# Work between two attentions moved to other engines and reordered

### Which function is being tuned?

```python
x = x + attn_a(layernorm(x), ...)   # 16 heads of 64, rotary and Fourier terms, softmax over 512 tokens
x = x + ffn(layernorm(x), ...)      # 128 -> 512, exact gelu, 512 -> 128, weights binarized
x = x + attn_b(layernorm(x), ...)   # 16 heads of 8 in chunks of 128, plus attention to the chunks' means
x = x + ffn(layernorm(x), ...)

def _binarize(w):
    alpha = jnp.mean(jnp.abs(w), axis=1, keepdims=True)
    return alpha * jnp.sign(w)      # forward value

# attn_a
qkv = x @ w_qkv.T
q = q * cos + rotate_half(q) * sin + fenc   # k likewise
attn = softmax(einsum('bhid,bhjd->bhij', q, k) * scale)
out = einsum('bhij,bhjd->bhid', attn, v) -> (b, n, 1024)
return out @ w_out.T + b_out
```

### Which lines change?

Three things: the constants (hi and lo parts of the second attention's weights, biases, alpha) are made on GpSimd after its last step of the first attention, and the alpha and value-bias rows are multiplied in the first step; the last pair has a step of its own, where output sums of pairs 4 and 5 are made early; and half 0 is put ahead of half 1 in the work between the attentions.

```diff
+    def pool_constants(self, pool, made):
+        pool.wait_ge(self.later_in, self.LATER)
+        for raw, hi, _, scale in self.to_split:
+            pool.tensor_scalar(hi, raw, scale, None, ALU.mult).then_inc(made, 1)
+            pool.tensor_scalar(raw, raw, scale, None, ALU.mult).then_inc(made, 1)
+        pool.tensor_scalar(wb["qk_bias"][:], self.bias_raw[:], BSCALE, None, ALU.mult).then_inc(made, 1)
+        for n, (raw, hi, lo, _) in enumerate(self.to_split):
+            pool.wait_ge(made, 2 * n + 2)
+            pool.tensor_tensor(lo, raw, hi, ALU.subtract).then_inc(made, 1)
+        pool.wait_ge(self.alpha_reduced, 1)
+        pool.tensor_scalar(wf["alpha1"][:], wf["alpha1"][:], 1.0 / DIM, None, ALU.mult).then_inc(made, 1)
...
+    def act_rows(self, act):
+        act.wait_ge(self.bv_projected, 1)
+        act.wait_ge(self.alpha_summed, 1)
+        act.activation(self.rows_copy[:], self.rows, ACT.Copy).then_inc(self.rows_copied, 1)
+    def pool_rows(self, pool):
+        pool.wait_ge(self.rows_copied, 1)
+        alpha = self.rows_copy[:, P:2 * P].unsqueeze(1).to_broadcast([P, HT, DIM])
+        pool.tensor_tensor(self.wf["w2"][:], alpha, self.wf["w2"][:], ALU.mult).then_inc(self.rows_set, 1)
+        pool.tensor_tensor(self.added_rows[:], self.rows_copy[:, 0:P], self.bo_rows[:], ALU.add).then_inc(self.rows_set, 1)
...
+        def project_out_ahead(g):
+            pe.wait_ge(sum_copied, g.sums())
+            pe.wait_ge(ot_copied, g.number - 1)
+            sums = [(t, a) for t in (0, 1) for a in (SUMMED, SUMMED + 1)] + [(TILES - 1, a) for a in range(SUMMED)]
+            for n, (t, a) in enumerate(sums):
+                to = side[:, min(t, 2) * P:(min(t, 2) + 1) * P]
+                done = pe.matmul(to, ot[:, a, t * P:(t + 1) * P], wo[:, a, :], start=(n == 0),
+                                 stop=(n == len(sums) - 1), skip_group_check=True)
...
         def finish():
-            last = at(STEPS - 1)
-            last_output(0, range(SUMMED, STEPS - 1))
-            turn_last(0)
+            g, last = at(STEPS - 2), at(STEPS - 1)
+            turn_half(last, 0)
+            turn_half(g, 1)
+            last_output(0, range(SUMMED + 2, STEPS - 1))
+            last_output(0, range(STEPS - 1, STEPS))
             values(last, 2)
-            last_output(0, range(STEPS - 1, STEPS))
+            last_output(1, range(SUMMED, SUMMED + 2))
             values(last, 3)
-            last_output(1, range(SUMMED, STEPS - 1))
-            turn_last(1)
+            last_output(1, range(SUMMED + 2, STEPS - 1))
             f1.norm.pe_turn(pe, 0)
-            last_output(1, range(STEPS - 1, STEPS))
+            turn_half(last, 1)
             fill(banks[:, 5, :], 2)
             f1.pe_expand(pe, 0)
+            last_output(1, range(STEPS - 1, STEPS))
             fill(banks[:, 5, :], 2)
...
             score(g, 3)
+            pe.wait_ge(sin_steps[1], 3)
+            between.pe_value_bias(pe)
+            between.pe_alpha(pe, prep.signs_ready)
             unscored(g, 2)
...
+        def last_step():
+            last, g = at(STEPS - 2), at(STEPS - 1)
+            by_heads(g, 0)
+            values(last, 2)
+            project_out_ahead(g)
+            by_heads(g, 1)
+            values(last, 3)
+            turn_half(last, 0)
+            by_heads(g, 2)
+            values(g, 0)
+            values(g, 1)
+            by_heads(g, 3)
...
+        run(pool, step)
+        between.pool_rows(pool)
+        prep.pool_constants(pool, between.made)
+        add_out_ahead(at(STEPS - 1))
         between.pool_tables(pool)
...
                 if u == 0 and not nxt.there():
-                    between.dve_scale_second(dve)
-                    between.dve_rows(dve)
+                    prep.dve_alpha(dve)
...
-            if g.at(6):
-                for n in range(3):
-                    prep.dve_other_lo(dve, n)
-                prep.dve_alpha(dve)
-                between.dve_widen(dve)
+            if not nxt.there():
+                normalise(g, 0)
             probs_lo(g, 2)
...
+        copy_last()
+        dve.wait_ge(x_added, STEPS - SUMMED + 1)
         add_last(0)
         f1.norm.dve_moments(dve, 0)
+        probs_lo(at(STEPS - 1), 3)
+        f1.norm.dve_apply(dve, 0)
         normalise(at(STEPS - 1), 1)
-        f1.norm.dve_apply(dve, 0)
         f1.norm.dve_lo(dve, 0)
...
         def begin():            # PE
+            between.wait_for_constants(pe)
+            pe.wait_ge(between.rows_set, 2)
             f1.pe_contract(pe, 0, range(0, 3))
             f1.norm.pe_turn(pe, 1)
             f1.pe_contract(pe, 0, range(3, HT))
             fill(bank[5], 2)
             f1.pe_expand(pe, 1)
-            fill(bank[5], 2)
+            norm.pe_turn(pe, 0)
             f1.pe_contract(pe, 1, range(0, 3))
-            norm.pe_turn(pe, 0)
+            project_qk(0)
             f1.pe_contract(pe, 1, range(3, HT))
-            fill(bank[5], 3)
-            project_qk(0)
             fill(bank[5], 3)
...
         def begin():            # ACT
             f1.norm.act_hi(act, 1)
-            f1.act_gelu(act, 1)
+            f1.act_gelu(act, 1, range(0, 2))
             norm.act_hi(act, 0)
-            act.activation(warm[:], ident[:, 0:1], ACT.Exp)
+            f1.act_gelu(act, 1, range(2, HT))
             round_qk(0)
             copy_item(0, 0)
             copy_item(0, 2)
             norm.act_hi(act, 1)
             value_columns(0)
+            act.activation(warm[:], ident[:, 0:1], ACT.Exp)
...
         def begin():            # DVE
-            f1.norm.dve_lo(dve, 1)
+            between.wait_for_constants(dve)
             f1.dve_sum(dve, 0)
             dve.wait_ge(f1.summed, 1)
             norm.dve_moments(dve, 0)
+            f1.norm.dve_lo(dve, 1)
             norm.dve_apply(dve, 0)
             norm.dve_lo(dve, 0)
+            split_qk(0)
             f1.dve_sum(dve, 1)
             dve.wait_ge(f1.summed, 2)
             norm.dve_moments(dve, 1)
-            split_qk(0)
+            copy_item(0, 1)
+            copy_item(0, 3)
             norm.dve_apply(dve, 1)
             mean_x(0)
-            copy_item(0, 1)
-            copy_item(0, 3)
+            maxima(0)
             norm.dve_lo(dve, 1)
-            maxima(0)
+            maxima(1)
             mean_x(1)
-            maxima(1)
```

More of the change, by code:

```diff
@@ L344, in __init__ @@
         self.added_rows = s.sb("added_rows", [P, DIM], F32)
-        self.bv_out = banks[:, 7, 0:P]
-        self.alpha = banks[:, 7, P:2 * P]
+        self.rows = banks[:, 6, 0:2 * P]
+        self.bv_out, self.alpha = self.rows[:, 0:P], self.rows[:, P:2 * P]
+        self.rows_copy = s.sb("rows_copy", [P, 2 * P], F32)
         self.bias_in = s.sem("bias_in")
@@ L349, in __init__ @@
         self.bv_projected = s.sem("bv_projected")
-        self.rows_added = s.sem("rows_added")
         self.alpha_summed = s.sem("alpha_summed")
-        self.alpha_taken = s.sem("alpha_taken")
+        self.rows_copied = s.sem("rows_copied")
+        self.rows_set = s.sem("rows_set")
+        self.made = s.sem("made")
         self.zeroed = s.sem("zeroed")
@@ L373, in pe_value_bias, with pool_widen, wait_for_constants @@
         pe.matmul(self.bv_out, self.bv_wide[:], self.wb["o"][:], start=True, stop=True).then_inc(self.bv_projected, 1)
[L375 to L390, removed]
+    def pool_widen(self, pool, later_in, later):
+        pool.wait_ge(self.bias_in, 32)
+        pool.wait_ge(later_in, later)
+        pool.tensor_scalar(self.bv_wide[:], self.bv[:].to_broadcast([P, P]), 2.0, None, ALU.mult).then_inc(self.widened, 1)
+    def wait_for_constants(self, eng):
+        eng.wait_ge(self.made, 11)
+    def act_rows(self, act):
[7 more added lines that the diff above has]
+        pool.tensor_tensor(self.added_rows[:], self.rows_copy[:, 0:P], self.bo_rows[:], ALU.add).then_inc(self.rows_set, 1)
     def pool_tables(self, pool):
@@ L473, in first_attention @@
     last_added = s.sem("last_added")
+    last_copied = s.sem("last_copied")
     consts_set = s.sem("consts_set")
@@ L522, in output_columns, with turned_half @@
         return slice(t * P, (t + 1) * P)
+    def turned_half(g, half):
+        if g.ahead(1).there():
+            return side[:, 2 * half * P:2 * (half + 1) * P]
+        return (banks[:, 1, 0:2 * P], side[:, 0:2 * P])[half]
     def rotate(eng, which, g):
@@ L704, in values @@
                     pe.wait_ge(sin_steps[1], 3)
+                    pe.wait_ge(between.rows_copied, 1)
             pe.wait_ge(pt_split, 4 * g.number + u + 1)
@@ L721, in turn_out @@
             pe.wait_ge(heads_ready, 2 * p + 2)
[L722 to L725, removed]
+            pe.wait_ge(v_copied, p + 2)
             for t in range(TILES):
@@ L730, in project_out @@
         def project_out(g):
-            pe.wait_ge(ot_copied, g.number if g.ahead(1).there() else g.number - 1)
-            if not g.ahead(1).there():
-                pe.wait_ge(sum_copied, g.sums())
+            pe.wait_ge(ot_copied, g.number)
```

(111 more changed lines are left out.)

32 lines of the change are left out of this document (4 added, 28 removed).

### Where does the old version spend its time?

How to read it: one execution, slowest core, us unless ns; L and a number is a source line. 1 busy time by engine, 2 the same in 40 slices (tenths; PEclk the granted TensorE clock), 3 DMA queues, 4 the chain that set the end, 5 groups by cost and what they waited for, 6 DMA issues and landing times.

```text
span 185.4 us, 6402 instructions; the slowest of 8 cores (177.6 to 185.4 us)
## 1 busy us (share of the span) xinstructions
PE 164.4 (89%) x2637; PEld 117.6 (63%) x2637; DVE 150.8 (81%) x277; ACT 130.8 (71%) x210; POOL 97.2 (52%) x102
## 2 busy tenths in 40 slices
PE   7896659899898897989999999899987999997774
PEld 7533327586575674766877787787745556664564
DVE  3889999899999999999999999565599556587432
ACT  3327875899997997999999958745674344454483
POOL 0356597889999889889999270014210301003320
PEclk9999988999999999999999999999998555899999
DMA  4999022031230220220300000000000000000001
GB/s 108 257 309 273 11 57 61 13 76 34 47 75 0 60 60 0 60 62 14 88 19 4 5 0 4 4 0 0 4 0 4 0 0 5 0 4 0 4 0 57
DMA packets 6308, 8.24 MB, mean 44 GB/s; under 512 B 1734, under 2 KB 3559, under 8 KB 6280
## 3 DMA queue, kind: packets, MB, share of 16 engines
q1 hardware_dynamic: 6136, 7.57, 15.9%
q10 hardware_dynamic: 144, 0.26, 0.4%
HBM read 4.42 MB, written 0.26 MB: 25 GB/s over the span
## 4 chain that ended last, share of the span: by engine, by line
PE 38%; DVE 31%; issue 13%; ACT 12%; POOL 3%; DMA 2%; DVEq 0%; ACTq 0%; POOLq 0%
DVE ah_neg_max L1112 11%; DVE ah_pt_lo L1120 8%; ACT m_banks L870 4%; PE m_banks L1279 4%; PE m_banks L1549 3%; PE m_banks L1574 3%; PE m_banks L1560 3%; PE m_banks L670 3%; ACT ah_pt_hi L879 2%; DVE ah_cos_part L1081 2%; DMA m_x_all<-in_x 2%; PE m_banks L653 2%; PE m_banks L712 1%; PE m_banks L756 1%; PE m_banks L73 1%
## 5 line engine op out<-in xcount | busy, mean ns | idle before, releaser
L1120 DVE TENSOR_TENSOR ah_pt_lo<-m_banks,ah_pt_hi 128x1024 f16<-128x1024 f32 x32 | 38.9, 1217 | 2.2 <-ACT ah_pt_hi L879 2.2
L1112 DVE TENSOR_REDUCE ah_neg_max<-m_banks 128x2 bf16<-128x1024 f32 x32 | 38.9, 1214 | 0.2
L870 ACT ACTIVATE m_banks<-m_banks 128x1024 f32<-128x1024 f32 x32 | 32.6, 1020 | 7.0 <-PE m_banks L653 7.0
L879 ACT ACTIVATE ah_pt_hi<-m_banks 128x1024 f16<-128x1024 f32 x32 | 32.8, 1025 | 0.9
L712 PE MATMUL m_banks<-ah_v_hi,ah_pt_hi 128*128 128x65 f16 x256 | 27.2, 196 | 0.6 <-DVE ah_heads_out L1129 0.2
L712 PEld LDWEIGHTS m_banks<-ah_v_hi,ah_pt_hi 128*128 128x128 f16 x256 | 23.4, 98 | 5.7 <-issue 3.9
L713 PE MATMUL m_banks<-ah_v_lo,ah_pt_hi 128*128 128x64 f16 x256 | 27.0, 194 | 0.0
L714 PE MATMUL m_banks<-ah_v_hi,ah_pt_lo 128*128 128x65 f16 x256 | 26.9, 195 | 0.0
L714 PEld LDWEIGHTS m_banks<-ah_v_hi,ah_pt_lo 128*128 128x128 f16 x256 | 23.8, 98 | 0.0
L713 PEld LDWEIGHTS m_banks<-ah_v_lo,ah_pt_hi 128*128 128x128 f16 x256 | 23.7, 99 | 0.1
L541 POOL TENSOR_TENSOR ah_sin_part<-aw_four,ah_sin_part 128x512 f32<-128x512 f32 x15 | 19.2, 1280 | 8.1 <-DVE ah_sin_part L1095 7.1
(11 more groups left out here) (234 smaller groups left out, 416.9 us busy)
## 6 DMA issues: line engine op xcount, KB each, us to landing
ah_sin_part<-ah_qk_full SPq DMA_DIRECT2D x48, 64.0 KB, 2.1
p_w_raw<-in_w_a SPq DMA_DIRECT2D x1, 768.0 KB, 10.1
aw_wo<-in_wo_a SPq DMA_DIRECT2D x1, 512.0 KB, 9.2
p_w_raw<-in_w_a SPq DMA_DIRECT2D x2, 192.0 KB, 5.8
p_w_raw<-in_w_a SPq DMA_DIRECT2D x1, 384.0 KB, 7.8
m_x_all<-in_x ACTq DMA_DIRECT2D x1, 256.0 KB, 3.5
aw_cos<-in_cos SPq DMA_DIRECT2D x1, 256.0 KB, 4.9
aw_sin<-in_sin SPq DMA_DIRECT2D x1, 256.0 KB, 6.1
```

What stands on the lines that cost most here:

```text
L870: act.activation(turned[:, u % 2, :, :, :], turned[:, u % 2, :, :, :], ACT.Exp, scale=A_SCALE).then_inc(exp_ready, 1)
L879: act.activation(pt_hi[:, u, :, :, :], turned[:, u % 2, :, :, :], ACT.Copy).then_inc(pt_hi_ready, 1)
L1112: dve.tensor_reduce(neg_max[:, u, :], scores[:], AX.X, ALU.max, negate=True).then_inc(max_ready, 1)
L1120: dve.tensor_tensor(pt_lo[:, u, :, :, :], turned[:, u % 2, :, :, :], pt_hi[:, u, :, :, :], ALU.subtract).then_inc(pt_split, 1)
```

### How long did it take before?

| what | value |
|---|---|
| time, median of 3 runs | 183.47 us (182.44, 183.47, 194.4) |
| span of the profiled execution (its slowest core, 4) | 185.4 us |
| spans of the 8 cores | 178.9, 180.5, 178.3, 177.8, 185.4, 177.6, 179.4, 178.9 us |
| median of cores 4 to 7 | 179.2 us |
| granted clock of core 4, 145 to 150 us | 0.50 |
| busy, PE / DVE / ACT / POOL | 164.4 / 150.8 / 130.8 / 97.2 us |
| DVE busy from 100 to 110 us, and 110 to 115 us | 9.93 of 10 us, 4.96 of 5 us |
| DVE busy from 115 to 135 us | 3.05 + 3.33 + 2.53 + 2.98 us of 20 us |

### What was predicted before the run?

VectorE was taken to set the pace in the first attention's second half, and a serial chain its end. Terms: -1.5 - 1.8 - 1.4 + 0.6 = -4.1 us, so 179.3 us, range 176.5 to 182.8 us.

### What happened to the run time?

New time over old: 1.104, so slower.

The changed kernel takes 200.74 us (199.84 to 202.3, 4 runs), the kernel before 182.95 us beside it (181.53 to 194.4, 4 runs); the ratio is 1.104, 95% interval 1.096 to 1.113. The forecast was 179.3 us. Ratios here leave out the runs of either kernel in which one die ran longer at a lower clock than the other; where no such ratio stands, the median and the range of all runs are given.

A forecast was written before the change was run, and what follows sets the result against it.

The forecast's parts named there:

- four terms: Whole kernel: 1.5 us off VectorE, 1.8 us behind the last scores, 1.4 us further on, against 0.6 us added in the first step.
- the strongest way to a slower kernel: Between the attentions: thinner TensorE work loses fill products, more cores fall to half clock, 187 us; slower given 0.07.
- Half 0 ahead gives 0.5 us: Between the attentions: half 0 going ahead of half 1 on VectorE was counted as 0.5 us off.
- the table load 0.9 us: Between second norm's input rounding and that of q and k: moving Exp's 1.28 us table load to idle time saves 0.9 us.
- VectorE gives back 1.5 us: Second half of first attention: splits, widening, w2 scaling and row sum go to GpSimd, the reduction stays; 1.5 us removed.
- The last pair's own step gives 1.8 us: Behind the last scores: pairs 4 and 5 summed ahead, copy halved, values of units 2 and 3 behind half 0; 1.8 us off.
- The first step costs 0.6 us: First step of the first attention: five more f32 products and a copy on a tight path add about 0.6 us.
- The 0.13 us: Price taken per f32 product, from which the first step's added 0.6 us was estimated.

### Why was the prediction wrong?

The forecast was 179.3 us, from four terms; measured were 200.74 us, against 182.95 us before.

**The main cause: TensorE loses its full clock on most cores, because the reordered work between the attentions leaves it idle.** Half 0's work was put ahead of half 1's at places on TensorE, VectorE and ScalarE, and five fill products (results unused, they only keep TensorE busy) were dropped. TensorE then waits 1.45 us for the low part of half 1 and 2.10 us for half 1's second norm, behind that the granted clock is 0.50, and most cores end the kernel with it: 23 of 32 cores of the four runs have a mean clock below 0.9 and a median span of 197.2 us, where the changed kernel's five cores at full clock have 179.8 us. With the work between the attentions put back (order and fills), the rest of the change kept, the kernel took 181.77 us and 1 of 80 cores fell below 0.9; with that work alone put into the kernel before, it took 201.52 us and 29 of 48 fell.

Two parts of it were told apart. With VectorE's order put back and TensorE's and ScalarE's left, 9 of 40 cores fell and the kernel still took 197.73 us; with the five fill products back as well, 2 of 80 fell and it took 183.29 us. So the missing fills are enough to lose cores, and VectorE's order adds to it. The two gaps are not the whole story: with fifteen more fill products in them 13 of 48 cores still fell. Some falls come later, in the second attention's first units at 141 to 144 us, where no wait was above 0.62 us; there one core fell in the profiled execution of the kernel before too (0.56 from 142 to 144 us on core 4). What the gaps leave behind that makes such a late fall likelier stays open.

The Trainium skill, page "TensorE: Matmul & The Clock Gate", Part 1 ("The HAM clock gate"), states that throttled is the array's default and that activity releases it, 1.2 GHz idle and 2.4 GHz busy. The trace agrees with the fall: on core 3 TensorE was busy 0.44 of 2 us from 136 to 138 us, and then the granted clock was 0.50, the 1.2 GHz level. It does not agree with the return: core 0 was busy 10.00 of 10 us from 150 to 160 us and stayed at 0.50. There the measurement decides.

**The step that failed.** The sum had no term for a lost clock and counted 0.5 us of gain for half 0 going ahead. The prediction named the fall as the strongest way to a slower kernel ("more cores fall to the half clock"), but gave it 187 us and 7%; the range ended at 182.8 us. The price was read from one core of the kernel before, where the clock came back at about 159 us (0.53 on average from 150 to 160 us) and the core ended 6.2 us above the median of its die. In the changed kernel most fallen cores did not come back and ended some 17 us late. And the chance was set without working out the gaps from the new order: that VectorE now sums half 0 before it makes half 1's low part that TensorE waits for, that half 1's last feed-forward products now stand behind half 0's q and k products, and that five fills are gone, all stand in the diff.

**"Half 0 ahead gives 0.5 us, the table load 0.9 us": wrong, also at full clock.** The first maxima of the second attention came 3.1 us later on core 3 (140.83 against 137.74 us). About 1.2 us of that is the half clock: with both gaps filled VectorE waited 1.18 us ahead of these maxima instead of 2.34 us. With both gaps filled, full cores took 180.1 us against 177.5 us with the old order: 2.6 us lost. The table load did leave the chain, but half 0's q and k were rounded no earlier (133.41 against 133.37 us on core 3), and half 1's feed-forward sum came 2.4 us later. Most of this is not VectorE's: with VectorE's order and the fills put back, TensorE's and ScalarE's order left, full cores still took 179.45 us, 2.0 us above the old order, and half 1's feed-forward sum waited 1.97 us for its last products, which TensorE now makes behind half 0's q and k products.

**"VectorE gives back 1.5 us": 0.8 us arrived.** On core 3 the maxima ahead of the place where the splits had stood came 0.43 us earlier (101.19 against 101.62 us), those behind it 1.70 us (103.52 against 105.22 us): 1.27 us gained. But the last maxima of that attention came only 1.25 us earlier (109.84 against 111.09 us), 0.8 us more than the 0.43: in between the second set (0.80 us) went and the reduction (0.6 us) came in, and VectorE waited 0.36 us for scores that stand behind the early output products in TensorE's program. The 0.3 us that are left lie in small delays of single instructions. **"The last pair's own step gives 1.8 us": more than that for half 0, not for the kernel.** Half 0's sum of the first attention's output came 2.95 us earlier (117.33 against 120.28 us), half 1's only 0.19 us (124.05 against 124.24 us), and TensorE takes both halves in one fixed order, with half 1's turn ahead of half 0's last feed-forward products. Little of the gain arrives: with the old order between the attentions, first-attention changes kept, the ratio to the kernel before is 0.994 (0.989 to 1.000), some 1 us. That half 1's path holds the rest is argued from the rows, not shown: making the low part of unit 3 first left half 1's sum where it was (123.98 against 123.95 us) and the ratio at 0.997 (0.992 to 1.001).

**"The first step costs 0.6 us": wrong in sign there, and wrong in its price.** The 0.13 us was that of a row, and the profile has two rows for each of these f32 products: the five took 1.55 us, not 0.6. But they went into a gap of 2.92 us, around which all eight cores of the kernel before lost the clock; the sixth maxima came 1.17 us earlier, 1.4 us with the start's shift. About 0.6 us of that was lost at the ninth maxima already, where VectorE waited 0.62 us for ScalarE.

### What carries over to other kernels?

An order is only as good as its worst in-order reader. Here half 0's q and k products were put ahead of half 1's last feed-forward products, while half 0's scores still stood behind half 1's turn: half 0 gained nothing and half 1 came 2 us late. So walk each wait of the new order through all programs. Count fill products and useful products alike as what holds TensorE's clock, and work out each new gap before a fill is dropped; here two gaps of 1.4 to 2.1 us cost 14 to 19 us, with two of about 1.0 us 2 of 80 cores fell. With eight cores and the slowest as the time, a fall that hits one core in four is in nearly every run (9 of 40 cores, four of five runs), so count cores, not medians. And before a row is used as a price, compare its count with the program's: a row need not be a product.

### What did the runs show of the hardware?

- A core that fell to 0.50 often did not return though TensorE was busy without a break: 10.00 of 10.00 us from 150 to 160 and from 160 to 170 us on core 0, clock 0.50 in both. Core 3 of the same execution was back within 4 us; core 2 was too, and fell again at 144 us. Core 4 of the kernel before and core 4 of the kernel with filled gaps were back at 158 to 160 us and ended at 185.4 and 185.5 us; the profiled cores that did not come back ended at 192.6 us and more. What decides between them stays open.
- The same gaps on the same execution do not act alike: all eight cores had the 1.45 us gap, but only cores 6 and 7 fell behind it (clock 0.87 and 0.88 from 125 to 130 us, 0.50 from 130 to 132 us, 0.96 and 0.94 from 132 to 134 us); behind the 2.10 us gap every core of this execution ran at 0.50 for a while. In the other three runs of the changed kernel 5 of 24 cores kept a mean of 1.0.
- Around an idle stretch of 2.92 us every core of the profiled execution of the kernel before lost the clock (0.50 to 0.57 from 26 to 28 us); with 1.55 us of f32 products inside it every core of the changed kernel kept 1.00 there.
- The start of the second attention, from 138 to 144 us, lost the clock on single cores of four profiled kernels, the kernel before among them, with no wait of TensorE above 0.62 us behind 138 us: busy 1.44 of 2 us, then 0.68 and 0.50, on core 3 with the old order.
